# Half of the down-weight rows made ternary by VectorE alone

**Profile.** The page is one execution under the profiler, slowest core; times in us unless marked ns, Lnnn a source line. Parts: engine busy times, 40 slices in busy tenths (PEclk is TensorE's granted clock), DMA queues, the critical chain, the costliest instruction groups (busy, mean ns, idle before and its releaser), DMA issues.

```text
span 3405.1 us, 54955 instructions; the slowest of 8 cores (3368.1 to 3405.1 us)
## 1 busy us (share of the span) xinstructions
PE 3191.3 (94%) x16811; PEld 1495.2 (44%) x16878; DVE 2353.9 (69%) x4512; ACT 1353.8 (40%) x1857; POOL 56.2 (2%) x65
## 2 busy tenths in 40 slices
PE   1386999999999999999999999999999999999997
PEld 0132444444444444444444444444444444444443
DVE  4575667766776776777666776776666766777674
ACT  5674333433333343434333433343333434343332
POOL 2111000000000000000000000000000000000000
PEclk9697999999999999999999999999889999999999
DMA  9775444443344344434443443344333444344433
GB/s 299 234 231 167 89 87 87 93 93 88 85 94 94 81 90 93 93 78 95 91 93 73 96 89 92 83 95 90 72 83 81 91 94 92 76 95 90 92 75 72
DMA packets 755570, 347.78 MB, mean 102 GB/s; under 512 B 719827, under 2 KB 719956, under 8 KB 752980
## 3 DMA queue, kind: packets, MB, share of 16 engines
q1 hardware_dynamic: 743556, 276.12, 36.8%
q0 software_dynamic: 11728, 68.16, 6.2%
HBM read 135.47 MB, written 33.55 MB: 50 GB/s over the span
## 4 chain that ended last, share of the span: by engine, by line
PE 86%; DMA 5%; issue 3%; SPq 2%; DVE 2%; ACT 2%; POOL 0%; DVEq 0%; ACTq 0%; POOLq 0%
PE pF L583 25%; PE pF L575 25%; PE pF L656 23%; PE pS L534 6%; PE pF L666 3%; PE pS L602 2%; SPq L370 1%; PE pF L618 1%; DMA xqT<-rows_b 1%; DMA expT<-exp 1%; DMA wd<-wgT 1%; ACT wide L817 1%; DMA small<-wdT 1%; SPq L378 0%; DMA qkraw<-qk 0%
## 5 line engine op out<-in xcount | busy, mean ns | idle before, releaser
L575 PE MATMUL pF<-wg,xqT 128*128 128x512 fp8e4 x4032 | 963.5, 382 | 8.3 <-ACT gsb L847 8.3
L583 PE MATMUL pF<-wu,xqT 128*128 128x512 fp8e4 x4032 | 964.6, 383 | 2.2 <-DVE h_sb L1123 2.2
L656 PE MATMUL pF<-wd,hqT 128*128 128x512 fp8e4 x3968 | 953.4, 381 | 7.0 <-DMA hqT<-hq_b 7.0
L847 ACT ACTIVATE gsb<-pF,xst 128x512 f32<-128x512 f32 x510 | 350.1, 687 | 844.1 <-PE pF L575 836.5
L575 PEld LDWEIGHTS pF<-wg,xqT 128*128 128x128 bf16 x4032 | 396.6, 98 | 492.0 <-issue 40.3
L583 PEld LDWEIGHTS pF<-wu,xqT 128*128 128x128 bf16 x4032 | 386.8, 99 | 428.9 <-issue 33.3
L1123 DVE SCALAR_TENSOR_TENSOR h_sb<-pF,xst,gsb 128x512 f32<-128x512 f32 x504 | 376.7, 747 | 264.5 <-ACT gsb L847 150.6
L656 PEld LDWEIGHTS pF<-wd,hqT 128*128 128x128 bf16 x3968 | 348.6, 98 | 318.6 <-issue 23.2
L782 ACT ACTIVATE exp<-pS,nmax 128x384 bf16<-128x384 f32 (+1 forms) x512 | 278.6, 573 | 290.7 <-DVE nmax L1174 197.3
L1129 DVE TENSOR_REDUCE hst<-h_sb 128x1 f32<-128x512 f32 x512 | 345.9, 676 | 0.3 <-DVE wu L996 0.2
L1174 DVE TENSOR_REDUCE nmax<-pS 128x1 f32<-128x384 f32 (+1 forms) x512 | 281.3, 549 | 55.4 <-DVE pS L1170 1.8
(11 more groups left out here) (140 smaller groups left out, 1924.1 us busy)
## 6 DMA issues: line engine op xcount, KB each, us to landing
xb<-x SPq DMA_DIRECT2D x64, 512.0 KB, 3.9
xr<-x SPq DMA_DIRECT2D x64, 512.0 KB, 3.8
y<-xr SPq DMA_DIRECT2D x64, 512.0 KB, 3.5
wd<-wdT POOLq DMA_DIRECT2D x12, 1024.0 KB, 10.4
wide<-wgT POOLq DMA_DIRECT2D x5, 2048.0 KB, 26.7
wide<-wuT POOLq DMA_DIRECT2D x5, 2048.0 KB, 21.2
small<-wdT POOLq DMA_DIRECT2D x16, 512.0 KB, 5.7
expT<-exp SPq DMA_TRANSPOSE x512, 2.3
```

The costliest lines, as they stand in the source:

```text
L575: mm = e.matmul(out=bank(2 * n + 2), lhsT=xqT[t % 2][:, k * 128:(k + 1) * 128], rhs=wg_sb[:, k, n * 512:(n + 1) * 512], start=(k == 0), st ...
L583: mm = e.matmul(out=bank(2 * n + 3), lhsT=xqT[t % 2][:, k * 128:(k + 1) * 128], rhs=wu_sb[:, k, n * 512:(n + 1) * 512], start=(k == 0), st ...
L656: e.matmul(out=bank(nb), lhsT=hqT[:, k * 128:(k + 1) * 128], rhs=wd_sb[:, k, nb * 512:(nb + 1) * 512], start=(k == 0), stop=False)
L847: e.activation(out=g_sb[n % 2][:], in_=source, func=AF.Silu, scale=xst[t % 3][:, 25:26]).then_inc(Ss, 1)
```

**Starting point.**

| | before |
|---|---|
| time, median of 3 | 3384.55 us (3382.21 to 3427.52) |
| the profiled execution | 3406.84 us, span 3405.1 us |
| spans of the cores | 3368.1 to 3405.1 us |
| TensorE busy | 3191.3 us (94%) |
| VectorE busy | 2353.9 us (69%) |
| ScalarE busy | 1353.8 us (40%) |

**Reference program.**

```python
def _weight_quant(w):
    scale = 1.0 / jnp.clip(jnp.mean(jnp.abs(w)), 1e-05)
    wq = jnp.clip(jnp.round(w * scale), -1.0, 1.0) / scale
    return w + jax.lax.stop_gradient(wq - w)
def _bitlinear(x, w):
    return jnp.einsum('bsi,oi->bso', _act_quant(x), _weight_quant(w))
def _L0_ffn_ref(x, w_gate, w_up, w_down):
    gate = jax.nn.silu(_bitlinear(x, w_gate))
    up = _bitlinear(x, w_up)
    return _bitlinear(gate * up, w_down)
# xn = layernorm(x); w_down is 1024 x 4096
x = x + _L0_attn_ref(xn, ...) + _L0_ffn_ref(xn, w_gate, w_up, w_down)
```

**Patch.** Of the 32 rows, those at odd places of the order (1, 3, ..., 31) are no longer scaled by ScalarE. VectorE makes them in two passes: the first multiplies by the scale and takes the minimum with 1, writing int32 (which rounds) in place; the second waits for it, takes the maximum with -1 and writes fp8. The rows at even places are made as before. The place of every row in VectorE's program, the loads and the slots stay.

```diff
--- before.py
+++ after.py
@@ -299,6 +299,9 @@
 
         def turned(row):
             return Vwd, down_rows.index(row) + 1
+
+
+        rows_alone = tuple(range(1, 32, 2))
 
         row_loads = ((0, 0, turned(2)), (1, 1, turned(3)), (12, 2, turned(4)), (13, 3, turned(5)),
                      (14, 8, turned(8)), (15, 9, turned(9)), (16, 10, turned(10)), (17, 11, turned(11)),
@@ -829,6 +832,8 @@
 
             def scale_row(i):
                 row = down_rows[i]
+                if i in rows_alone:
+                    return
                 if row in row_landed:
                     e.wait_ge(*row_landed[row])
                 e.activation(out=row_place[row].bitcast(I32), in_=row_place[row], func=AF.Identity,
@@ -1013,7 +1018,17 @@
 
             def ternary_row(i):
                 row = down_rows[i]
-                e.wait_ge(Ssc, len(scaled) + i + 1)
+                if i in rows_alone:
+                    if row in row_landed:
+                        e.wait_ge(*row_landed[row])
+                    chained(e.tensor_scalar(out=row_place[row].bitcast(I32), in0=row_place[row],
+                                            scalar1=wmean[:, 6:7], scalar2=1.0, op0=OP.mult, op1=OP.min))
+                    settle()
+                    e.wait_ge(Vwd, i)
+                    e.tensor_scalar(out=wd_sb[:, row, :], in0=row_place[row].bitcast(I32), scalar1=-1.0,
+                                    scalar2=None, op0=OP.max, saturate=False).then_inc(Vwd, 1)
+                    return
+                e.wait_ge(Ssc, len(scaled) + i + 1 - sum(j < i for j in rows_alone))
                 if i:
                     e.wait_ge(Vwd, i)
                 else:
```

**Predicted.** VectorE was taken to pace the first stretch, a chain alternating between VectorE and ScalarE the second. Terms 9 - 2 + 2 + 2 = 11 us, 1 taken off: 3384.55 + 10 = 3394.5 us; predicted 3394, range 3382 to 3405.

**Effect.** The kernel needs nearly the same time, 0.31% more.

The changed kernel took 3393.12 us (median of 7 runs) against 3382.21 us for the kernel before in the same series. The ratio is 1.0031, 95% interval 1.0018 to 1.0045: slower by 10.5 us (6 to 15), a small difference, clear of noise and inside 2%. Executions in which one die was disturbed are left out of every ratio here.

The account below looks back on a forecast made before the run.

Parts of the forecast that it names:

- The first stretch: Start-up, 242 to 274 us: VectorE sets the pace; the tile's last product and PE's down work come about 9 us later, less 2.
- nine rows at 1.0 us each: Rows 1 to 17, ahead of the third tile's last product: 0.75 us first pass plus 0.25 us wait for each.
- 2 us back: First stretch: about 2 us come back, because VectorE waited for loads and ScalarE after it.
- The two rows ahead of the scores: Two more odd rows before the scores begin: plus 2 us.
- 0.7 us for each of five steps: Second stretch, steps of 4.24 us between mask adds: one scaling leaves the chain, VectorE's passes enter; 3 us in all.
- some of it would hide behind loads: Second stretch: part of the 3 us is hidden by loads, so 2 us enter the sum.
- 1.7 us for the first pass, its wait and the overlapped closing pass: Each step of the second stretch: these enter the chain in place of one scaling of about 1.04 us.
- 1 us off: Steady part to the end: it follows serially, PE at 94% of the span, so nearly all 11 us carry through.
- The strongest rival: Start-up: relieved ScalarE speeds products, VectorE's extra passes fill its second-stretch waits; about 3380 us, no separate chance given.

**Why the prediction was right, and where its terms were off.**

**The main cause.** The kernel became slower by 10.5 us (6 to 15) because VectorE was given sixteen more passes of 0.75 us, 12 us, in a stage that it paces: early by its own time, later as a link of a chain with ScalarE. (Below, the first pass is this new one, and the closing pass is the last over a row, which writes fp8.) The stage from the second cast of the output weights to the last down row went from 61.34 to 71.45 us. With sixteen passes of 0.69 us added to VectorE and ScalarE still scaling every row it took 71.77 us; with ScalarE's sixteen scalings dropped and no pass added it took 58.70; with the change but row loads an eighth as wide, 71.49. Nothing after the stage makes it up: on cores 4 to 7, 3070.2 to 3073.5 us followed the last row before and 3071.6 to 3078.7 after.

**The first stretch.** From the second cast of the output weights to the third tile's last product the prediction took nine rows at 1.0 us each, 0.75 for the first pass and 0.25 for the wait on it, and 2 us back, as VectorE had waited for loads and for ScalarE: 7 us in all; it was 6.1 in the median of the cores, 5.6 on core 0. Direction and mechanism were right: VectorE's busy time there grew by 5.84 us on core 0 and the stretch by 5.64. Two terms were mis-sized, and their errors cancel in part. The nine rows added about 6.8 us, 0.76 each: the eight groups of two to four rows between other work grew by 5.67 us together on core 0, where 1.1 had come back. A row cost less than 1.0 us because VectorE had already waited between two closing passes before (they start 0.78 us apart, 264.61 to 265.39, and not 0.61), and the new pass fills that gap. What came back was 0.7 us and not 2. On six of the eight cores it was one wait of VectorE, 0.60 us, for ScalarE's gate activation, so that ScalarE did have the part in it that the prediction gave it. On cores 0 and 1 it was a wait of 1.1 us for PE, whose clock was lower there. A wait of VectorE for a load, which the prediction also named, is not in the stretch on any core. Loads took something instead of giving it back on one core: core 2 with the change waited 2.17 us for a scaling whose row had come late, and with the row loads cut to an eighth of their columns its stage fell from 73.52 to 71.48 us.

**The two rows ahead of the scores.** Forecast 2 us for the two odd rows between the last product and the first mask add, measured 1.9. Here a load wait did show before: this part took 6.67 us on core 2, where ScalarE waited 2.24 us for a row, and 5.23 on four others.

**The softmax heads.** The prediction had 0.7 us for each of five steps, wrote 3 us for them (five times 0.7 are 3.5), and took 2 as some of it would hide behind loads. Measured were 0.5 us a step, 2.4 in all, and nothing hidden, since the part took the same 25.18 us with the row loads cut to an eighth. The size of a step was too large and the hiding was not there, and the two errors nearly cancel. The step is a chain between two engines. One turn of it on core 0, its two closing passes before, and then the whole turn with the change:

```profile
290.08 0.69 DVE L1021 TENSOR_SCALAR wd<-small 128x1024 fp8e4<-128x1024 int32 x1 [1.78 <-ACT small L834]
291.12 0.69 DVE L1021 TENSOR_SCALAR wd<-small 128x1024 fp8e4<-128x1024 int32 x1 [0.34 <-ACT small L834]
```

```profile
305.79 0.29 DVE L1181 TENSOR_TENSOR pS<-pS,mask_s 128x128 f32<-128x128 f32 x1
306.19 0.42 DVE L1189 TENSOR_REDUCE nmax<-pS 128x1 f32<-128x256 f32 x1
...
306.71 0.47 ACT L785 ACTIVATE exp<-pS,nmax 128x256 bf16<-128x256 f32 x1 [3.23 <-DVE nmax L1189]
307.08 1.14 ACT L839 ACTIVATE small<-small,wmean 128x1024 int32<-128x1024 f32 x1
...
308.39 0.69 DVE L1036 TENSOR_SCALAR wd<-small 128x1024 fp8e4<-128x1024 int32 x1 [1.78 <-ACT small L839]
...
309.00 0.75 DVE L1024 TENSOR_SCALAR small<-small,wmean 128x1024 int32<-128x1024 f32 x1
...
309.93 0.69 DVE L1028 TENSOR_SCALAR wd<-small 128x1024 fp8e4<-128x1024 int32 x1 [0.17 <-DVE small L1024]
310.54 0.29 DVE L1181 TENSOR_TENSOR pS<-pS,mask_s 128x128 f32<-128x128 f32 x1
```

The maximum ends at 306.61, exp starts at 306.71, one scaling ends at 308.22, three passes of VectorE follow until 310.62, and the next mask add starts at 310.54. VectorE is idle 1.78 us of it, and yet each pass lies on the path, because the idle time is the wait for the scaling. With only the five odd rows between the heads changed the step was 4.73 us against 4.25.

The whole difference lies between the starts of the two closing passes: 1.04 us before (290.08 to 291.12), where the second waits for its scaling, and 1.54 with the change (308.39 to 309.93), 0.61 for the closing pass ahead and 0.93 for the first pass with its wait. The prediction put 1.7 us for the first pass, its wait and the overlapped closing pass in place of that 1.04; 1.54 entered. The other kernels fit: with ScalarE's scalings dropped the two start 0.80 us apart and the step is 4.01 us, with a pass added and all scalings kept 1.83 us apart and the step is 5.05.

**To the end of the kernel.** The prediction took 1 us off for what the steady part might absorb. The stage grew by 10.1 us and the kernel by 10.5 (6 to 15), so nothing absorbed shows, though an amount of a few us could not be told. The forecast of 10 us came as close as it did because these errors were small and partly, by luck, cancelled: 7 for 6.1, 2 for 1.9, 2 for 2.4, and 1 taken off for 0.

**The other way out.** The strongest rival had ScalarE, busy 28.6 of 32 us, deliver the gate activations late and speed the products up once relieved, to about 3380 us. It had one grain of truth: one gate activation of the stretch was late, by 0.6 us, on six cores. With ScalarE's sixteen scalings dropped and nothing put in their place the first stretch lost 1.0 us, against the 5.1 us that nine added passes of VectorE cost there. Perfetto Trace Analysis of the Trainium skill, section "Identifying the Most-Contended Engine", would have the engine of the highest occupancy optimised first. Of these two that was ScalarE in the first stretch on core 0, 31.53 of 33.37 us against VectorE's 29.70, and on four more cores, while on cores 4, 6 and 7 it was VectorE by up to 0.6 us. On the five cores the trace does not bear the rule out, and two engines so close in occupancy are not told apart by it. What told them apart was the waits: before, VectorE waited in the whole stretch 0.6 us for ScalarE and at most 0.2 for PE (1.1 for PE and nothing for ScalarE on cores 0 and 1), and PE's first down product waited 7.1 us for VectorE's last one.

**What to carry to other kernels.**

Moving work from one engine to another pays by the path of that stage and not by the engines' mean shares: VectorE was busy 69% of the whole span and was the pace maker of the one stage that the change touched. Where two engines hand a row back and forth, count the chain of one turn, since a pass there costs its whole length and its wait (0.80 us a step for a pass of 0.69) even on an engine that is idle more than half of the time. To see where a change of 0.3% comes from, take marks inside the trace on every core: with the change the stage agreed within 0.03 us on seven of eight cores, where the times of the kernel spread over several. Look at each core before believing one: a wait that core 0 showed was there on two cores of eight, with TensorE at a lower clock.

**What the runs showed of the hardware that was not expected.**

A wait of VectorE for its own last pass cost 0.17 to 0.25 us. With the change, a first pass that waits for no earlier pass began 0.61 us behind the closing pass ahead of it (251.22 to 251.83 us on core 0), before that one's 0.69 us were over. A closing pass that waits for another closing pass, of 0.68 us, began 0.78 us behind it (264.61 to 265.39 before). The closing pass that waits for the first pass began 0.92 us behind it (251.83 to 252.75), 0.17 us of it idle; 0.06 of the 0.31 more is the longer duration of the first pass (0.75 against 0.69). VectorE: DVE Perf Modes of the Trainium skill, section "The DRAIN you can't avoid", reports that in a chain of eight copies a semaphore after each cost nothing extra. The trace here, with other operations, differs, and the measurement decides.

ScalarE's 7.8 us of waiting for one row load ahead of a gate activation cost nothing on core 0: with loads an eighth as wide the stage took 71.48 us there instead of 71.45. On core 2 the same wait was 10.2 us long, and there VectorE waited 2.17 us for the scaling and the stage took 73.52 us.
